# Layer 0's expert products over high and low parts, and source indices fetched per group from DRAM

**Profiler page.** How to read it: one execution, slowest core, us unless ns; L and a number is a source line. 1 busy time by engine, 2 the same in 40 slices (tenths; PEclk the granted TensorE clock), 3 DMA queues, 4 the chain that set the end, 5 groups by cost and what they waited for, 6 DMA issues and landing times. The chain is left out here.

```text
span 5319.4 us, 86049 instructions
## 1 busy us (share of the span) xinstructions
PE 4030.3 (76%) x27160; PEld 3645.4 (69%) x27160; DVE 3378.0 (64%) x6747; ACT 2144.7 (40%) x3777; POOL 2812.0 (53%) x2722
## 2 busy tenths in 40 slices
PE   3565655554999999999999991655656656499999
PEld 3444444444899999999999991544444444399999
DVE  6777777765777777777777778622222223767776
ACT  2000000003777777777777771200000001366666
POOL 1777777753766666666666660277777774000000
PEclk8888888875999999999999996788888888799999
DMA  3222222212221211212222225233333332200000
GB/s 108 55 55 56 55 55 55 55 40 101 38 45 43 43 41 42 45 43 43 43 41 45 43 42 199 91 104 103 103 103 104 105 103 59 92 22 20 20 20 17
DMA packets 182362, 331.80 MB, mean 62 GB/s; under 512 B 58802, under 2 KB 94876, under 8 KB 178140
## 3 DMA queue, kind: packets, MB, share of 16 engines
q0 software_dynamic: 99328, 177.64, 15.2%
q1 hardware_dynamic: 79180, 144.16, 8.1%
q10 hardware_dynamic: 3600, 6.56, 0.4%
HBM read 271.62 MB, written 56.53 MB: 62 GB/s over the span
## 5 line engine op out<-in xcount | busy, mean ns | idle before, releaser
L1435 POOL DMA_INDIRECT rgraph_rows<-t_src,rgraph_stage x1024 | 1188.3, 1160 | 689.6 <-DVE rgraph_val L1509 382.4
L1522 DVE TENSOR_TENSOR rgraph_wide<-rgraph_hoth,rgraph_part 128x680 fp32r<-128x680 f32 x1024 | 831.8, 864 | 376.1 <-PE rgraph_sums L1653 349.4
L518 POOL DMA_INDIRECT gin_rows<-t_row,gin_stage x832 | 786.5, 945 | 487.8 <-issue 265.7
L1653 PE MATMUL rgraph_sums<-rgraph_wide,rgraph_hot 128*128 128x340 f32 x6144 | 1023.4, 322 | 16.1 <-DVE rgraph_wide L1522 12.7
L1653 PEld LDWEIGHTS rgraph_sums<-rgraph_wide,rgraph_hot 128*128 128x128 f32 x6144 | 958.1, 189 | 28.8 <-issue 19.3
L518 POOL DMA_INDIRECT att_rows<-t_msg,att_stage x832 | 785.5, 944 | 269.0 <-issue 266.2
L658 PE MATMUL att_psW<-att_val,att_hot 128*128 128x260 f32 x1664 | 543.6, 498 | 445.0 <-DVE att_val L584 280.7
L658 PE MATMUL gin_psW<-gin_rows,gin_hot 128*128 128x256 f32 x1664 | 536.3, 493 | 440.3 <-DMA gin_rows<-t_row,gin_stage 251.4
L658 PEld LDWEIGHTS att_psW<-att_val,att_hot 128*128 128x128 f32 x1664 | 414.2, 255 | 574.1 <-issue 485.4
L658 PEld LDWEIGHTS gin_psW<-gin_rows,gin_hot 128*128 128x128 f32 x1664 | 414.5, 255 | 562.2 <-issue 480.3
L1564 ACT ACTIVATE rgraph_hot<-rgraph_iota,rout_lo 128x384 fp32r<-128x384 f32 x1024 | 546.2, 604 | 294.1 <-PE rgraph_sums L1653 281.0
(11 more groups left out here) (277 smaller groups left out, 6169.3 us busy)
## 6 DMA issues: line engine op xcount, KB each, us to landing
rgraph_lob<-t_lo SPq DMA_DIRECT2D x128, 256.0 KB, 3.2
t_y<-rgraph_y SPq DMA_DIRECT2D x100, 256.0 KB, 2.3
addex_y<-t_y SPq DMA_DIRECT2D x25, 1024.0 KB, 4.9
rgraph_rows<-t_src,rgraph_stage POOLq DMA_INDIRECT x1024
att_rows<-t_msg,att_stage POOLq DMA_INDIRECT x832, 2.5
gin_rows<-t_row,gin_stage POOLq DMA_INDIRECT x832, 2.8
all_X<-x_in SPq DMA_DIRECT2D x1, 6400.0 KB, 21.2
t_hT<-proj_hT SPq DMA_DIRECT2D x25, 256.0 KB, 2.2
```

What stands on the lines that cost most here:

```text
L518: pool.indirect_dma_start(out=rows[s][:, t, :], out_offset=None, in_=table, in_offset=bass.IndirectOffsetOnAxis(ap=stage[s][:, t:t + 1], a ...
L1435: pool.indirect_dma_start(out=rows[s][:, t, :], out_offset=None, in_=table_src, in_offset=bass.IndirectOffsetOnAxis(ap=stage[s][:, t:t + 1 ...
L1522: done = nc.vector.tensor_tensor(wide[c % 2][:, p, :, :, :], hoth[:, tiles, :].unsqueeze(3).to_broadcast([P, TC, H3, SC]), part[:, p, tile ...
L1653: done = nc.tensor.matmul(sums[:, b, 0:H3 * SC], hot[:, t, b * P:(b + 1) * P], wide[c % 2][:, p, t - c * TC, :, :].rearrange("p n c -> p ( ...
```

**Timings so far.**

| quantity | value |
|---|---|
| profiled execution, its own time | 5321.18 us |
| its span | 5319.4 us |
| busy: TensorE, VectorE, ScalarE, GpSimd | 4030.3, 3378.0, 2144.7, 2812.0 us |
| 2100 to 2600 us (routing with experts): TensorE, VectorE, ScalarE, GpSimd busy | 498.94, 377.98, 381.17, 315.74 of 500 us |
| granted TensorE clock in it | 1.00 |
| 3560 to 4700 us (second graph layer, mostly): TensorE, VectorE, ScalarE, GpSimd busy | 672.79, 371.15, 123.01, 674.33 of 1140 us |
| granted TensorE clock in it | 0.82 |
| routing gathers | 1,024, of 1160 ns each |
| gathers of either graph layer | 832, of 944 to 945 ns each |

**Task.**

```python
x = x + L0_gnn(layernorm(x), edge_index, edge_attr_2)     # 106,250 edges sorted by target, attention of 4 heads
x = x + L0_ffn(layernorm(x), edge_index2)                 # a graph attention over 131,072 edges routes to 4 experts
x = x + L1_gnn(layernorm(x), edge_index)                  # sum of x[src] over the 106,250 edges, product, batch norm
x = x + L1_ffn(layernorm(x))                              # 6 experts of three products, top 2

# L0_ffn, per expert ei; every node goes through all four:
hh = jax.nn.gelu(x @ W1[ei] + b1[ei], approximate=False)  # 256 -> 512
out = out + g[..., None] * (hh @ W2[ei] + b2[ei])         # 512 -> 256
```

**Change tried.** Layer 0's second product (hid times w2) was a plain float32 matmul. It now runs over a high and a low part of each operand, as the hidden product did before: `PASSES` is (0,0), (0,1), (1,0). ScalarE writes the gelu to one buffer `full` and a copy of it in the matmul type, VectorE the difference; w2 is split once, beside w1. The source indices are clamped once in `prepare`, written to DRAM, and fetched per group into `stage` by SyncE; the expert output `y` has one buffer instead of two; two tables of places are kept in bfloat16.

```diff
# prepare: once
+            sp.dma_start(src2[:, :], src2_in[:, 0:G2 * T]).then_inc(src2_loaded, 16)
...
+            sp.wait_ge(clamped, 2)
+            sp.dma_start(t_i1, src[:, :]).then_inc(clamped_out, 16)
+            sp.dma_start(t_i2, src2[:, :]).then_inc(clamped_out, 16)
...
+            nc.vector.tensor_scalar(src[:, :], src[:, :], N - 1, 0, ALU.min, ALU.max).then_inc(clamped, 1)
+            nc.vector.tensor_scalar(src2[:, :], src2[:, :], N - 1, 0, ALU.min, ALU.max).then_inc(clamped, 1)
...
# sorted_graph (SyncE in place of VectorE)
+            def put(n, s):
+                sp.dma_start(stage[s][:, :], t_i1[:, at(n, T)]).then_inc(staged[s], 16)
+            def next_one(n, s):
+                sp.wait_ge(landed[s], (n - s) * (8 * T) + 16 * T)
+                put(n + 2, s)
...
-                nc.vector.tensor_scalar(stage[s][:, :], gr.src[:, at(n, T)], N - 1, 0,
-                                        ALU.min, ALU.max).then_inc(src_staged, 1)
...
# Places
-        self.hi = m.sb("hi", [P, NG])
-        self.hip = m.sb("hip", [P, NG])
+        self.hi = m.sb("hi", [P, NG], BF16)
+        self.hip = m.sb("hip", [P, NG], BF16)
...
# routing_with_experts
-        hid = [m.sb(f"hid{s}", [P, M0, W]) for s in range(2)]
-        y = [m.sb(f"y{s}", [P, 2, D]) for s in range(2)]
+        full = m.sb("full", [P, M0, W])
+        hid = [[m.sb(f"hid{s}{k}", [P, M0, W], F32R) for k in range(2)] for s in range(2)]
+        y = m.sb("y", [P, 2, D])
...
# SyncE, group n
+                    sp.wait_ge(landed[s], (n - s) * (8 * T) + 16 * T)
+                    put(n + 2, s)
                     sp.wait_ge(hotT_ready, n + 2)
...
# VectorE, at the end of group n
+            def low(i, e):
+                u_ = i * EX0 + e
+                dve.wait_ge(hid_high, u_ + 1)
+                nc.vector.tensor_tensor(hid[e % 2][1][:, :, :], full[:, :, :], hid[e % 2][0][:, :, :],
+                                        ALU.subtract).then_inc(hid_ready, 1)
...
                 if j == 0 and not first(i):
+                    low(i - 1, 3)
                     take(i - 1, 2)
+                if j in (1, 2, 3) and not none(i):
+                    low(i, j - 1)
                 if j == 1 and not first(i):
                     take(i - 1, 3)
...
# ScalarE
-                wait(act, y_made, u_ - 1)
+                wait(act, hid_ready, u_)
...
-                    nc.scalar.activation(hid[e % 2][:, k, :], psH[k // 2][:, k % 2, :], ACT.Gelu,
-                                         bias=b1[:, e, k:k + 1]).then_inc(hid_ready, 1)
+                    nc.scalar.activation(full[:, k, :], psH[k // 2][:, k % 2, :], ACT.Gelu,
+                                         bias=b1[:, e, k:k + 1]).then_inc(full_ready, 1)
+                act.wait_ge(full_ready, u_ * M0 + M0)
+                wait(act, y_made, u_ - 1)
+                nc.scalar.activation(hid[e % 2][0][:, :, :], full[:, :, :], ACT.Copy).then_inc(hid_high, 1)
...
# TensorE, rows_of
-                        done = nc.tensor.matmul(psY[:, q, :], hid[e % 2][:, k, q * P:(q + 1) * P],
-                                                w2[:, e, k, :], start=(k == 0), stop=(k == M0 - 1))
+                        for a, b in PASSES:
+                            done = nc.tensor.matmul(psY[:, q, :], hid[e % 2][b][:, k, q * P:(q + 1) * P],
+                                                    w2[a][:, e, k, :], start=k == 0 and (a, b) == PASSES[0],
+                                                    stop=k == M0 - 1 and (a, b) == PASSES[-1])
...
# layernorm_stats of layer 0's feed-forward part: the split of the weights
-                            [tuple(t[:, :, :, :] for t in (whole_w1, *w1))])
+                            [tuple(t[:, :, :, :] for t in ts) for ts in ((whole_w1, *w1), (whole_w2, *w2))])
```

More of the change, by code:

```diff
@@ L361, in __init__ @@
     def __init__(self, m):
-        self.src = m.sb("src", [P, (G1 + 2) * T], I32)
         self.rel = m.sb("rel", [P, G1 * T])
@@ L369, in __init__, with prepare @@
         self.diff = m.sb("diff", [P, W])
-def prepare(nc, prefix, gr, src_in, dst_in, first_in, ident, ACC, tri, ex, loads, dst2_in, t_lo):
+def prepare(nc, prefix, gr, src_in, dst_in, first_in, ident, ACC, tri, ex, loads, dst2_in, t_lo, src2_in, t_i1, t_i2):
     with ExitStack() as stack:
@@ L387, in prepare @@
         low2 = m.sb("low2", [G2, GE], BF16)
+        src = m.sb("src", [P, G1 * T], I32)
+        src2 = m.sb("src2", [P, G2 * T], I32)
+        src2_loaded = m.sem("src2_loaded")
+        clamped = m.sem("clamped")
+        clamped_out = m.sem("clamped_out")
         loaded = m.sem("loaded")
@@ L405, in _ @@
             sp.dma_start(first[:, :], first_in.partition_broadcast(P)).then_inc(loaded, 16)
-            sp.dma_start(gr.src[:, :], src_in).then_inc(loaded, 16)
+            sp.dma_start(src[:, :], src_in[:, 0:G1 * T]).then_inc(loaded, 16)
+            sp.dma_start(src2[:, :], src2_in[:, 0:G2 * T]).then_inc(src2_loaded, 16)
             sp.dma_start(dst2[:, :], dst2_in).then_inc(dst2_in_, 16)
@@ L411, in _ @@
             sp.dma_start(t_lo, low2[:, :]).then_inc(low2_out, 16)
+            sp.wait_ge(clamped, 2)
+            sp.dma_start(t_i1, src[:, :]).then_inc(clamped_out, 16)
+            sp.dma_start(t_i2, src2[:, :]).then_inc(clamped_out, 16)
             sp.wait_ge(inputs_in, 16 * len(loads))
             sp.wait_ge(low2_out, 16)
+            sp.wait_ge(clamped_out, 32)
         @block.gpsimd
@@ L447, in _ @@
             nc.vector.tensor_copy(low2[:, :], dst2[:, :]).then_inc(low2_ready, 1)
+            nc.vector.tensor_scalar(src[:, :], src[:, :], N - 1, 0, ALU.min, ALU.max).then_inc(clamped, 1)
+            dve.wait_ge(src2_loaded, 16)
+            nc.vector.tensor_scalar(src2[:, :], src2[:, :], N - 1, 0, ALU.min, ALU.max).then_inc(clamped, 1)
             dve.wait_ge(any_ready, 1)
@@ L461, in __init__, with sorted_graph @@
         self.attr, self.shift, self.smax = attr, shift, smax
-def sorted_graph(nc, prefix, table, row, gr, C, ACC, weigh, flag=None):
+def sorted_graph(nc, prefix, table, row, gr, C, ACC, weigh, t_i1, flag=None):
     with ExitStack() as stack:
@@ L492, in sorted_graph @@
         step = m.sem("step")
-        src_staged = m.sem("src_staged")
+        staged = [m.sem(f"staged{s}") for s in range(2)]
         gathering = m.sem("gathering")
@@ L513, in gather @@
             def gather(n, s):
-                pool.wait_ge(src_staged, n + 1)
+                pool.wait_ge(staged[s], (n - s) * 8 + 16)
                 wait(pool, rows_used if weigh else summed, n - 1)
@@ L523, in _, with body @@
             when(pool, flag, lambda: pairs(pool, G1, gather))
+        @block.sync
+        def _(sp):
+            def put(n, s):
[3 more added lines that the diff above has]
+                put(n + 2, s)
+            def body():
+                for s in range(2):
+                    put(s, s)
+                pairs(sp, G1 - 2, next_one)
+            when(sp, flag, body)
         @block.vector
         def _(dve):
-            def put(n, s):
-                nc.vector.tensor_scalar(stage[s][:, :], gr.src[:, at(n, T)], N - 1, 0,
-                                        ALU.min, ALU.max).then_inc(src_staged, 1)
             def put_attr(n, s):
@@ L555, in group @@
                 dve.wait_ge(landed[s], (n - s) * (8 * T) + 16 * T)
-                put(n + 2, s)
                 if weigh:
@@ L599, in body @@
                 dve.wait_ge(consts_ready, 2)
-                for s in range(2):
-                    put(s, s)
                 if weigh:
@@ L668, in _, with stray_edges @@
             when(pe, flag, body)
-def stray_edges(nc, prefix, table, row, gr, C, ACC, weigh, flag):
+def stray_edges(nc, prefix, table, row, gr, C, ACC, weigh, t_i1, flag):
     with ExitStack() as stack:
         m = Mem(nc, stack, prefix)
+        src = m.sb("src", [P, G1 * T], I32)
         stage = m.sb("stage", [P, T], I32)
@@ L690, in stray_edges @@
         step = m.sem("step")
+        src_in = m.sem("src_in")
         staged = m.sem("staged")
@@ L700, in stray_edges, with _ @@
         STEPS = 5 + (3 + H if weigh else 0) + HB * 2
+        @block.sync
+        def _(sp):
+            when(sp, flag, lambda: sp.dma_start(src[:, :], t_i1).then_inc(src_in, 16))
         @block.gpsimd
@@ L718, in body @@
             def body():
+                dve.wait_ge(src_in, 16)
                 with dve.Fori(0, G1) as g:
-                    nc.vector.tensor_scalar(stage[:, :], gr.src[:, at(g, T)], N - 1, 0,
+                    nc.vector.tensor_scalar(stage[:, :], src[:, at(g, T)], N - 1, 0,
                                             ALU.min, ALU.max).then_inc(staged, 1)
@@ L1279, in _, with routing_with_experts @@
             when(pe, flag, body)
-def routing_with_experts(nc, prefix, table_src, t_lo, tab, src_in, places, bound, gr, AGG, t_hT, t_y,
+def routing_with_experts(nc, prefix, table_src, t_lo, tab, t_i2, places, bound, gr, AGG, t_hT, t_y,
                          w1, b1, w2, b2):
```

(67 more changed lines are left out.)

**Outcome.** Change in run time: +0.77%.

The kernel takes 5364.9 us, the median of 6 runs (5358.02 to 5366.49), against 5324.2 us for the kernel before in as many: a ratio of 1.0077, 95% interval 1.0066 to 1.0087. The change costs 41 us. The profiled execution took 5358.02 us, 36.8 us more than that of before.

A forecast was written before the change was run, and what follows sets the result against it. The prediction took TensorE to bound the routing stage: 2.4 us saved and 2.5 lost per block, about +3 us over 25 blocks, plus 5 elsewhere: 5322 + 3 + 5 = 5330 us, range 5280 to 5375.

The forecast's parts named there:

- Where the change acts: Stage routing edges and running layer 0's experts, about 1,900 us, TensorE busy 499 of every 500 us: every microsecond counts.
- The saving: Layer 0's second product on TensorE: 3.6 us per unit becomes 3.0, saving 0.6 us each, 60 us in all.
- The two waits per block: After routing-stage groups adding one product, TensorE waits for VectorE's subtract: 1.1 and 1.4 us, 2.5 lost per block.
- The group with two products: In the routing stage, the group adding two products shows some 3 us of room.
- The rest: Outside the routing stage: some 5 us added for splitting the second weights and for storing and fetching indices.
- The strongest slower way: In the routing stage the subtract also waits for ScalarE; two waits per block grow to 2.5 us each, about 5392 us.

**Why the prediction came out as it did.**

I predicted 5330 us, in a range of 5280 to 5375, and called it no change; the kernel takes 5364.9 us, inside the range and slower by 0.77%. The main cause is the subtract on VectorE. It stands between the last outer product of a group and the first of the next, and TensorE waits for it after the two groups in five that add only one product: 55 us over the stage. That is shown: with the subtract alone left out these waits fell from 56.4 to 0.8 us and the kernel took 5300.8 us, 0.34% less than the kernel before; with the subtract moved to a place where VectorE waits anyway, and a second buffer so that ScalarE is not held by it, they were 3.4 us and the kernel took 5308.1 us with every operation in it. For the stage I forecast 3 us more and it took 32.3 us more: the saving was 15 us smaller than forecast and the turn of the loop, for which I had no term, cost 24 us, while the two waits came out 7 us smaller. That the time lies in my range is owed to the range's width and not to the sum.

- **Where the change acts: right.** I read TensorE as busy 499 of every 500 us in the routing stage, so that each microsecond it saves or waits counts. 32.3 of the 36.8 us between the profiled executions lie there.
- **The saving: too large.** I priced the second product at 3.6 us from its busy time over 100 units, and its replacement at 3.0 us, a saving of 60 us. A group's busy time includes the tail that overlaps the next instructions: 3.6 us busy, but 3.26 us from the product's start to the next start. From start to start it went from 3.26 to 2.80 us, about 45 us in all. That term was mis-sized by 15 us.
- **The two waits per block: right, and nearly the size.** I said 1.1 and 1.4 us, 62 us over 25 blocks; they were 1.0 to 1.35 and 1.06 us, 55 us more than before. (The 0.30 us that I read as TensorE's wait in the kernel before stands at a weight load; the matmuls there waited about 0.1 us.) The group with two products had room, as I said: after it, away from the turn of the loop, no wait appeared.
- **The turn of the loop: missing.** I had no term for it, and it cost 24 us of waits, and some 7 us more because the granted clock stood at 0.50 for 3.4 us after five of them (the other sums of the stage, about 10 us shorter than before, offset that). TensorE's loop code is loaded again after each branch, and TensorE goes on only 2.6 to 3.1 us after that load starts. The work still queued at the branch lasted 3.73 us before and 2.14 us after, since it is about 16 matmuls of the product ahead of the turn in both, and they are shorter now. With that one product put back as a plain matmul the wait there fell from 26.3 to 7.8 us. A smaller part goes with VectorE's code: with the change VectorE stood still for about 3.1 us per turn with nothing to wait for. With eight idle instructions in front of its loop this was gone, TensorE's wait fell to 19.6 us and the kernel took 5345.5 us. So the position of the code decides; that the loop then begins just ahead of the end of a loaded block is my reading and was not shown. TensorE's load starts 1.0 to 1.6 us after the branch in the two traces with three loads of 8,192 bytes per turn, and as late as 2.1 to 2.7 us in those with six. That the loads of the engines slow each other fits this, but was not tested by itself.
- **The rest: of the size forecast, but not shown.** I added 5 us for the second weights and the indices; outside the stage the profiled executions differ by 4.5 us, which is less than executions of one kernel differ among themselves (8.5 us after the change). The gathers of the second graph layer take 945 ns as before, those of the routing stage 1182 against 1160 ns. With the product put back and the index loads kept, the kernel took 12 us more than before, 7 of them at the turn.
- **The strongest slower way: not what happened.** I priced the subtract waiting for ScalarE. It does not: VectorE has no idle time before it in the changed kernel, and ScalarE's copy, which I took as hidden, is, since the waits went with the copy in place. The reverse came up when the subtract was moved to the middle of the next group with a single gelu buffer: ScalarE waited 68.8 us for the subtract, and TensorE's wait after the group with the second product alone rose from 27.4 to 45.4 us.

The Trainium skill, page "Runtime: NRT & Kernel Launch", section "Instruction fetch mechanics", says that a taken branch whose target isn't in the current two-page window forces a load of the target page before execution goes on, and gives blocks of 16 KiB. The trace agrees on the stall. It agrees on 16,384 bytes for TensorE; the loads that follow VectorE's and ScalarE's branches here are of 8,192 bytes, and there the measurement decides.

**What to carry to other kernels.**

Where an engine is full, price its work from start to start and not by the union of its busy time, and put an operation that another engine's next step waits for into a gap of its own engine, checking which buffer then holds whom: with one gelu buffer the moved subtract gained nothing, with two it gained 55 us. Ahead of a loop's turn, count how long the queued work lasts in microseconds: faster instructions cover less of the code load.

**What the runs showed of the hardware that I had not expected.**

- TensorE's queue at its loop's branch held 15 to 17 matmuls in both forms, 3.73 us of plain float32 ones and 2.14 us of the three-pass ones.
- The position of a loop's code matters. VectorE's loop is no longer than before (349 instructions per turn against 351), and began to lose about 3.1 us per turn; eight instructions more in front of it took the loss away.
- The clock fell after single short waits. With the change the granted clock fell from 1.00 to 0.50 for 3.4 us after 5 of the 11 waits of 2.0 to 3.0 us at the turn, with TensorE busy before and after each; the run with the subtract moved and one gelu buffer had 14 such falls, and the kernel before none in its loop.
